# A graph layer: sums over neighbours instead of a score matrix, and a new order of TensorE's work

**Profiler page.** How to read it: one execution, slowest core, us unless ns; L and a number is a source line. 1 busy time by engine, 2 the same in 40 slices (tenths; PEclk the granted TensorE clock), 3 DMA queues, 4 the chain that set the end, 5 groups by cost and what they waited for, 6 DMA issues and landing times. The chain is left out here.

```text
span 406.6 us, 8038 instructions
## 1 busy us (share of the span) xinstructions
PE 394.6 (97%) x2696; PEld 357.6 (88%) x2696; DVE 336.5 (83%) x1098; ACT 283.5 (70%) x499; POOL 218.0 (54%) x200
## 2 busy tenths in 40 slices
PE   7999999999999999999999999999999999999893
PEld 6889989999898999989899998989999898999681
DVE  3477898897979889798988979798897979887875
ACT  3549575868859586885958678595868859584672
POOL 1835456565555656555565655556565555644122
PEclk9999999999999999999999999999999999999999
DMA  8821407140441615044161513416160441411102
GB/s 258 307 74 42 167 3 207 54 171 37 96 165 54 206 54 184 24 110 151 54 206 55 164 44 93 168 54 206 54 183 25 97 164 54 155 54 27 52 1 104
DMA packets 19489, 44.50 MB, mean 109 GB/s; under 512 B 4340, under 2 KB 4468, under 8 KB 19444
## 3 DMA queue, kind: packets, MB, share of 16 engines
q1 hardware_dynamic: 19016, 43.20, 32.4%
q10 hardware_dynamic: 432, 0.79, 0.5%
HBM read 35.56 MB, written 8.42 MB: 108 GB/s over the span
## 5 line engine op out<-in xcount | busy, mean ns | idle before, releaser
L271 PE MATMUL ps<-w_hi,h_lo 128*128 128x258 f32 x256 | 74.0, 289 | 0.0
L271 PE MATMUL ps<-w_hi,h_hi 128*128 128x258 f32 x256 | 73.0, 285 | 0.0
L271 PE MATMUL ps<-w_lo,h_hi 128*128 128x258 f32 x256 | 72.3, 282 | 0.0
L999 POOL TENSOR_TENSOR q<-sq 128x512 f32<-128x512 f32 x31 | 43.2, 1395 | 41.2 <-ACT sq L520 41.2
L271 PE MATMUL ps<-zt_hi,w_lo 128*128 128x512 f32 x128 | 53.6, 419 | 0.0
L513 ACT ACTIVATE h<-ps,vec_cols 128x512 f32<-128x512 f32 x64 | 43.8, 685 | 13.1 <-PE ps L271 11.4
L988 POOL TENSOR_TENSOR u_lo<-u,u_hi 128x512 fp32r<-128x512 f32 x28 | 36.2, 1291 | 29.4 <-ACT u_hi L527 24.9
L271 PE MATMUL ps<-zt_hi,w_hi 128*128 128x512 f32 x128 | 50.7, 396 | 0.0
L271 PE MATMUL ps<-zt_lo,w_hi 128*128 128x512 f32 x128 | 50.5, 395 | 0.0
L543 ACT ACTIVATE x<-r,nmr,rstd 128x256 f32<-128x256 f32 x64 | 33.3, 591 | 23.2 <-DVE nmr L722 23.2
L271 PEld LDWEIGHTS ps<-w_lo,h_hi 128*128 128x128 f32 x256 | 48.8, 191 | 0.0
(11 more groups left out here) (132 smaller groups left out, 1110.9 us busy)
## 6 DMA issues: line engine op xcount, KB each, us to landing
xt_in<-in_xt SPq DMA_DIRECT2D x16, 512.0 KB, 7.5
x_in<-in_x SPq DMA_DIRECT2D x16, 512.0 KB, 7.1
out_x<-y SPq DMA_DIRECT2D x15, 512.0 KB, 2.6
at_in<-in_adj_t SPq DMA_DIRECT2D x16, 256.0 KB, 5.2
a_in<-in_adj SPq DMA_DIRECT2D x16, 256.0 KB, 5.4
mask_in<-in_nodemask SPq DMA_DIRECT2D x16, 256.0 KB, 6.0
dn_rows<-dn_dram SPq DMA_DIRECT2D x16, 256.0 KB, 4.7
f<-in_w_t SPq DMA_DIRECT2D x2, 512.0 KB, 9.1
```

The lines of the kernel that those rows point to most:

```text
L271: mm = nc.tensor.matmul(o, w[a], m[b], start=first and j == 0, stop=last and j == 2)
L999: Q.tensor_tensor(q1[:, half, :], sq[:, 2 * half, :], sq[:, 2 * half + 1, :], ALU.add).then_inc(s["q1_ready"], 1)
```

**Starting point.**

| what | value |
|---|---|
| profiled execution: its time / its span | 408.4 us / 406.6 us |
| PE busy | 394.6 us (97%) |
| DVE busy | 336.5 us (83%) |
| ACT busy | 283.5 us (70%) |
| POOL busy | 218.0 us (54%) |
| granted TensorE clock, mean | 0.998 |
| one stage, 200.0 to 223.8: PE / DVE / ACT / POOL busy | 23.80 / 20.82 / 17.56 / 13.78 us |
| x Wv products, 256 columns: start to start | 0.113 us |
| relu of a W1 chunk / its high part / its low part | 0.685 / 0.622 / 0.700 us |

**Reference program.**

```python
# x [64,128,256], adj [64,128,128]
q, k = split(X @ Wqk); v = X @ Wv
agg = einsum('bij,bjd->bid', adj, k * mask[:, :, None])
w = mask / 16 * einsum('bid,bid->bi', q, agg)
x1 = layernorm(X + softmax(w, axis=1)[:, :, None] * v)
# twice: D^-1 H B^-1 H^T (. @ W^T) + b, with H = (adj != 0)
h = layer_norm(relu(conv(x1, adj, W1, b1)), gamma, beta)
out = layernorm(x1 + conv(h, adj, W2, b2) + x1)
```

**Modification.** S = (x M) x^T, masked and summed, is replaced by agg = (adj mask)^T-product with x, one split product of 256 columns a graph (in plain float32 for the first two groups), and a row-wise dot of agg with T. The loads of adj and of the broadcast mask go; a mask column is loaded once. T is computed with x as the weights. GpSimd writes at_m, at_lo and x_lo, ScalarE at_hi and x_hi. The lists of the engines are reordered, and the zero columns of w2_lo are left out.

```diff
 # TensorE, one stage
-                s_product(n, ps_s)
-                w1_product(g, (0,))
+                agg_product(n, ps_agg)
+                w1_product(g, (0, 1))
                 w_transpose(n)
                 if last:
                     c2_split_product(last)
-                w1_product(g, (1,))
                 g_product(n)
...
-                w1_product(g, (2, 3))
-                if not early:
-                    p_transpose(n)
-                v_product(n, ALL[len(early):])
+                v_product(n, HALVES[0])
+                w1_product(g, (2,))
+                p_transpose(n)
+                w1_product(g, (3,))
+                v_product(n, HALVES[1])
...
                 for k in range(3):
                     w2_product(g, k)
-                q_transposes(g, ps_q)
-                w2_product(g, 3)
+                if not end:
+                    q_transposes(g, ps_q)
+                w2_product(g, 3, end)
+            def agg_product(n, o):
...
+                else:
+                    pe.wait_ge(s["at_lo_ready"], n.n + 1 - SPLIT_FROM)
+                    for k in range(GR):
+                        pe.wait_ge(s["x_lo_ready"], (n.n - SPLIT_FROM) * GR + k + 1)
+                        mm = split_product(o[:, k, :], (at_hi[:, k, :], at_lo[:, k, :]),
+                                           (x_hi[:, k, :], x_lo[:, k, :]), True, True)
 # VectorE, one stage
-                softmax_max(n)
                 if last:
                     base_rows(last)
+                softmax_max(n)
+                hidden_low(g, 0)
+                if last:
                     final_sum(last, read=read)
-                hidden_low(g, 0)
...
-                if last:
+                if last and m:
                     final_stats(last)
+                residual(n, HALVES[0])
                 hidden_low(g, 2)
-                if last:
+                x1_stats(n, HALVES[0])
+                hidden_low(g, 3)
+                if last and m:
                     final_aggregate(last)
-                hidden_low(g, 3)
-                residual(n, HALVES[0])
-                x1_stats(n, HALVES[0])
-                if last:
-                    final_bias(last)
                 residual(n, HALVES[1])
...
                 if m:
                     xt_low(m)
-                square_sums(g, ps_q)
+                    if last:
+                        final_bias(last)
+                    square_sums(g, ps_q)
 # GpSimd, one stage
                 if last:
                     hidden_rstd(last)
+                if n.n >= SPLIT_FROM:
+                    x_low(n, HALVES[1])
+                r_scale(n)
+                if last:
                     for ks in HALVES:
                         u_low(last, ks)
-                r_scale(n)
                 if m:
+                    masked_adj(m)
+                    at_low(m)
                     gp_low(g)
                 square_pair(g, 0)
                 if last and not late:
                     final_rstd(last)
                 square_pair(g, 1)
...
                 square_blocks(g)
-                x1_rstd(n)
...
+                else:
+                    x1_rstd(n)
                 if m:
-                    masked_adj(m)
+                    x_low(m, HALVES[0])
 # W2
-                                       (w2_hi[:, hc, :], w2_lo[:, hc, :]), hc == 0, hc == HC - 1)
+                                       (w2_hi[:, hc, 0:W2N], w2_lo[:, hc, :]), hc == 0, hc == HC - 1,
+                                       ps[:, W2_BANK[k], 0:D])
```

More of the change, by code:

```diff
@@ L119, in build_program @@
         st2 = sb("st2", [P, GR, 6])
[L120 to L123, removed]
+        mv2 = sb("mv2", [P, 2, GR, 2])
+        ve2 = sb("ve2", [P, 2, GR])
+        rstd2 = sb("rstd2", [P, 2, GR])
+        nmr2 = sb("nmr2", [P, 2, GR])
         y = sb("y", [P, 2, GR, D])
@@ L257, in _, with split_product @@
                         spread_dn(n)
-                    if m.n < NG:
-                        load_over(g, m)
             store(Group(0, NG - 2))
-            store_half(Group(0, NG - 1), HALVES[0], s["y_ready"], (NG - 1) * GR + 2)
-            store_half(Group(0, NG - 1), HALVES[1], s["y2_ready"], 2)
+            store_one(Group(0, NG - 1), 2, s["y2_ready"], 1)
+            store_one(Group(0, NG - 1), 3, s["y2_ready"], 2)
             sp.wait_ge(stored[0], 16 * (NG // 2))
-            sp.wait_ge(stored[1], 16 * (NG // 2 + len(HALVES) - 1))
+            sp.wait_ge(stored[1], 16 * (NG // 2 + 2))
         @block.tensor
         def _(pe):
-            def split_product(o, w, m, first, last):
+            def split_product(o, w, m, first, last, low=None):
                 for j, (a, b) in enumerate(((1, 0), (0, 1), (0, 0))):
-                    mm = nc.tensor.matmul(o, w[a], m[b], start=first and j == 0, stop=last and j == 2)
+                    mm = nc.tensor.matmul(o if low is None or b == 0 else low, w[a], m[b], start=first and j == 0,
+                                          stop=last and j == 2)
                 return mm
@@ L307, in t_product @@
                 wait(pe, s["r1_ready"], n.n * GR)
[L308 to L319, removed]
                 for k in range(GR):
                     for c in range(DC):
-                        mm = nc.tensor.matmul(o[:, k, :], tt[:, c, k * N:(k + 1) * N],
-                                              xt_in[:, n.par, c, k * N:(k + 1) * N], start=c == 0, stop=c == DC - 1)
-                mm.then_inc(s["s_done"], 1)
+                        if n.n == 0 and k == 0:
+                            pe.wait_ge(s["m_lo_ready"], c + 1)
+                        mm = split_product(ps_v[:, k, :], (xt[0][:, c, k * N:(k + 1) * N], xt[1][:, c, k * N:(k + 1) * N]),
+                                           (m_hi[:, c, :], m_lo[:, c, :]), c == 0, c == DC - 1)
+                mm.then_inc(s["t_done"], 1)
+            def agg_product(n, o):
+                wait(pe, s["gp_ready"], n.n)
+                if n.n < SPLIT_FROM:
+                    pe.wait_ge(s["at_m_ready"], n.n + 1)
+                    pe.wait_ge(x_loaded[n.par], 16 * (n.half + 1))
+                    for k in range(GR):
+                        mm = nc.tensor.matmul(o[:, k, :], at_m[:, k, :], x_in[:, n.par, k, :], start=True, stop=True)
+                else:
+                    pe.wait_ge(s["at_lo_ready"], n.n + 1 - SPLIT_FROM)
+                    for k in range(GR):
+                        pe.wait_ge(s["x_lo_ready"], (n.n - SPLIT_FROM) * GR + k + 1)
+                        mm = split_product(o[:, k, :], (at_hi[:, k, :], at_lo[:, k, :]),
+                                           (x_hi[:, k, :], x_lo[:, k, :]), True, True)
+                mm.then_inc(s["agg_done"], 1)
             def w_transpose(n):
@@ L351, in v_product, with z_product @@
                         mm.then_inc(s["v_done"], 2)
-            def z_product(g):
+            def z_product(g, o=ps_zt):
                 pe.wait_ge(s["gp_ready"], g.n + 1)
[L356 to L360, removed]
+                if g.n < NG - 1:
+                    wait(pe, s["u0_ready"], g.n * GR)
+                for c in range(DC):
+                    for k in range(GR):
+                        if c == 0:
+                            pe.wait_ge(s["x1_ready"], g.n * GR + k + 1)
+                        mm = nc.tensor.matmul(o[:, c, k * N:(k + 1) * N], x1[:, g.par, k, c * P:(c + 1) * P],
                                               gp[:, g.par, k, :], start=True, stop=True)
-                mm.then_inc(s["z_done"], 1)
+                    mm.then_inc(s["z_done"], 1)
             def w1_product(g, hcs):
                 for hc in hcs:
-                    if hc == 2:
+                    if hc == 2 and g.n < NG - 1:
                         wait(pe, s["f_ready"], g.n * GR)
@@ L379, in w1_product, with w2_product @@
                     mm.then_inc(s["w1_done"], 1)
-            def w2_product(g, k):
+            def w2_product(g, k, split=False):
                 if k >= 2:
@@ L384, in w2_product @@
                 for hc in range(HC):
+                    if split and hc == HC - 1:
+                        q_transposes(g, ps_q)
                     if k == 0:
@@ L437, in base_product, with step @@
                                      stop=False)
-            def step(g, n, last, early=()):
+            def step(g, n, last, end=False):
                 t_product(n)
                 z_product(g)
-                s_product(n, ps_s)
-                w1_product(g, (0,))
+                agg_product(n, ps_agg)
+                w1_product(g, (0, 1))
                 w_transpose(n)
@@ L480, in _ @@
                     step(Group(it, k), Group(it, k + 1), Group(it - 1, k + 1))
-            step(Group(0, NG - 2), Group(0, NG - 1), Group(0, NG - 3), HALVES[0])
+            step(Group(0, NG - 2), Group(0, NG - 1), Group(0, NG - 3), True)
             end = Group(0, NG - 1)
-            z_product(end)
+            z_product(end, ps_last_zt)
```

(114 more changed lines are left out.)

151 lines of the change are left out of this document (63 added, 88 removed).

**Outcome.** New time over old: 1.157, so slower.

The changed kernel takes 472.6 us (median of 6 runs, 470.02 to 473.44), the one before 408.32 us in the same measurement. The ratio is 1.157, 95% interval 1.155 to 1.158.

A forecast was written before the change was run, and what follows sets the result against it. TensorE was taken to bound the steady stages. Waits of 1.4 to 1.8 us a stage against 0.5 gained, about 0.9 net in 13 stages, 12 us, less 1.5 at the end, gave 418 us, range 405 to 424.

The forecast's parts named there:

- The bound: TensorE in the steady stages: busy in every slice with no measurable wait, a stage lasting 23.8 us.
- The gain: TensorE's stream: 0.34 us a stage from the sum, T unchanged, 0.1 to 0.2 from W2; about 0.5 us.
- The wait for q: TensorE's transposes of q: q ready 7.3 us after the last W1 product, transposes due at 5.9; 1.4 us each stage.
- The wait ahead of T for xt_lo: Behind q, rstd1 (1.0 us), bias and xt_lo (1.25) against 1.9 us of TensorE work: another 0.4 us of wait.
- The loss: Waits opened on TensorE, for q and before T: 1.4 to 1.8 us a stage.
- net loss: Loss of 1.4 to 1.8 us a stage against 0.5 gained: about 0.9 us net in 13 stages, 12 us.
- The end: At the end of the kernel, shorter serial pieces may give 1 to 2 us.

**Why the prediction was wrong.**

**What made the kernel slower.** The main cause is an order on GpSimd. The change computes rr (the scaled incidence matrix), and half of x_lo (the low part of x for the new sum), ahead of the low parts of u. So GpSimd runs them just when VectorE scales the u rows (W2's output, four instructions a stage). VectorE's rows stand still while GpSimd's operations run: the four rows took 4.44 us in twelve stages and 3.43 in the other two, in place of 1.64. zt_lo, the low part of z, stands behind them in VectorE's list and came late, and TensorE waited 31.3 us in total for it, 2.2 us a stage in the mean of 14, where it had waited not at all. With rr alone put back behind the low parts the changed kernel took 441.5 us in place of 472.6; with rr alone put ahead in the old kernel, it took 422.3 in place of 408.3 and the four rows 3.44. The three spacers of the new layout are not it: without them the rows took the same 1.05 us each in the mean and the kernel 476.0.

The Trainium skill, "SBUF — State Buffer", section "SBUF: two separate sides", calls the port pair that VectorE and GpSimd share "an exclusive lock, not a bandwidth split": a GpSimd operation and a VectorE operation that is in a two-port mode, or that has two SBUF inputs while the GpSimd one reads SBUF, take it in turn, each for its whole instruction. The trace agrees: a u row, with two SBUF inputs, takes 0.478 us alone and up to 1.479 beside GpSimd, while zt_lo, which reads PSUM and one SBUF tile, takes 0.69 in the mean before, with u_lo beside it, and 0.68 after. With one SBUF input p_row, the scaling of the softmax, rose from 0.31 to 0.72 in the mean; in which mode it ran no trace here shows.

The other half, 33 us, came off in steps, each with a new wait behind it. Starting from the order of rr, x_lo and VectorE's final aggregate put back (440.6 us): the store and reload of dn, the degrees' factor, put ahead of the store of y gave 5.6 us (435.0); the old order of x Wv, the transpose of p and the last two W1 chunks, with VectorE's residuals behind the fourth low part again, gave 4.8 more (430.2); the sum in plain float32, without the split's operands, 8.7 more (421.5). These were measured one on top of the other, in one execution each, and do not stand for themselves: the float32 sum gave 0.2 us where only rr had been put back (441.3 against 441.5). In these kernels the standstill had moved rather than gone: with x_lo at the end of the stage before, VectorE's hmu (four columns, two SBUF inputs) took 1.06 to 1.13 us in the mean in place of 0.17, ahead of the u rows, and the wait for zt_lo stayed at 6.4 to 7.1 us in total until the float32 sum did away with x_lo; the low parts h_lo took 0.97 to 1.08 in the mean in place of 0.70. Of the 13.8 us left, 7.3 are TensorE's wait for f, the final sum, that the change placed later on VectorE. That placement was not tried by itself, nor were the first stage (21.1 us in this last kernel, 18.8 in the old one), the end and the dots on VectorE, 256 columns wide instead of 128.

**The bound (right).** "TensorE bounds the steady stages" held for the kernel before, and in the changed one its waits made the stage longer, as the prediction said of every wait that the change opens.

**The gain, about 0.5 us a stage (wrong in size).** The prediction had 0.34 us from the sum, nothing from T and 0.1 to 0.2 from W2. The split sum did take less than the scores, 1.52 us against 1.71 (from 249.01 to the last start, 250.41, plus one distance), so 0.19: its products were 0.12 us apart, where 0.113 had been taken from x Wv, and the first distance was 0.21. T, with twice the products, took 2.86 against 2.76. The 48 W2 products of a stage stood 0.119 us apart (nine from 239.23 to 240.30) against 0.121 before (nine from 209.85 to 210.94), which is 0.1 us. Together that is about 0.2 us. In float32 the same sum took 1.54 us, so splitting it saved nothing on TensorE and cost GpSimd 3.9 us a stage.

**The wait for q, 1.4 us a stage (right chain, size too large).** The prediction had the final aggregate, behind the fourth low part on VectorE, delay GpSimd's chain to q (the sums of squares of h), whose transposes TensorE does inside W2. It did. After the last W1 product (235.02) q was there after 7.1 us, where 7.3 was predicted; that it is so near is in part luck, since the chain began 3.4 us after that product and not 3.2, and its first operation took 1.02 us and not the 1.44 of the old row. The transposes could have come at 6.1, where 5.9 was predicted, since W2 itself had been held up by 0.2. Between the two times lies 1.0 us; the profile counts 0.85 in this stage and 11.2 in total, 0.8 a stage. With the aggregate put ahead of that low part it fell to 0.2 us in total, yet the kernel only to 468.4, as a wait of 10.0 us for h_lo, the low part of the hidden layer, came in its place.

**The wait ahead of T for xt_lo, 0.4 us (right in kind, size too large).** It was 2.8 us in total, 0.2 a stage.

**The step that failed.** The loss was summed as 1.4 to 1.8 us a stage from those two waits alone; they came to 1.0. The prediction followed GpSimd's list only towards q. It never asked what the new place of rr and x_lo stands beside, and took VectorE's durations from the old rows as fixed. The term that it lacked, TensorE's wait for zt_lo behind the u rows, was 2.2 us a stage, the largest. With it came a second one that was also missing, the clock. In four of the stages the granted clock was 0.93 to 0.95, and they took 29.0 to 29.5 us where their neighbours took 27.7 to 27.9 at 1.00: about 6 us in total. In the one from 223.87 to 253.34, TensorE had stood idle for 2.3 us and then done five W1 products 0.23 to 0.34 us apart, before seven were 0.427 apart at a granted clock of 0.50, the lower level of 1.2 GHz. Behind the longest wait, 2.65 us ahead of 253.34, the products stayed 0.23 apart: such a wait did not always cost clock. With rr put back no such stage was left between 50 and 380 us. The sum itself also took the lower end of its own net loss, 0.9 of 0.9 to 1.3 us a stage, which changed little.

**The end, 1 to 2 us gained (wrong).** From the last g G', VectorE's scaling of G by the degrees, to the end of the span the kernel took 33.2 us against 31.9. Which of the changes at the end cost this was not tried.

**What to carry to other kernels.**

Before moving an elementwise operation to GpSimd, or within its list, write down which VectorE operations run beside it; in these traces those with two SBUF inputs grew by up to about the length of its operation, and a small one as much as a large one (hmu, four columns, from 0.17 to 1.13 us). A semaphore order that is free on one engine's list can be dear on another's, so price the neighbour in time as well as the dependence. Where TensorE is saturated and several chains just fit, count the slack of each against the new time and expect that removing one wait uncovers the next: here three kernels that all had rr put back, one with nothing else, one with x_lo and the aggregate moved too, one with the sum in float32, all ended at 441 us. Moving TensorE work ahead of a product takes time away from every chain that starts behind that product: with half of x Wv and the transpose of p put back behind the last W1 chunk, the waits for h_lo fell from 9.0 to 1.8 us in total.

**What the runs showed of the hardware.**

The standstill goes both ways. In the kernel that took 421.5 us (rr, the aggregate, dn's transfers and the order of the second half of the stage put back, the sum in float32), VectorE's base (two SBUF inputs) starts while GpSimd still runs u_lo and is stretched to 1.65 us (1.22 where it ran alone); GpSimd's copy of four columns, started while base ran, then takes 1.19 us and ends just behind it. The timeline of that kernel:

```profile
200.11 2.54 POOL L1011 TENSOR_TENSOR u_lo<-u,u_hi 128x512 fp32r<-128x512 f32 x2 [2.91 <-ACT u_hi L542]
...
202.09 1.65 DVE L805 TENSOR_TENSOR base<-x,b_half 128x1024 f32<-128x1024 f32 x1
202.60 1.19 POOL L978 COPY rr<-at_in 128x4 f32<-128x4 f32 x1
```

Beside the u rows the same copy took 0.36 us, and before the change 0.19. A row of such an operation in a trace thus holds its work and its standstill in one number, and it is listed under no wait: the u rows' busy time rose from 26.4 to 63.6 us with the same 64 instructions. The sign of it is the distance between the shortest and the median of one group, 455 and 1257 ns here.

In the changed kernel W2's fp32r products stood 0.12 us apart whether they had 256 or 258 columns (from 239.23 to 240.30 both kinds alternate). A float32 product of 256 columns, which the trace lists as two instructions, cost what three fp32r products did: 1.54 us for four graphs against 1.52.
